# Expert outputs summed by VectorE alone, column-group sums kept in PSUM, a shorter last matmul, and later weight loads, in a token-embedding, RNN and mixture-of-experts kernel

## The chip, the cores and the metric

The kernel runs on one core of a Trainium2 chip. The metric is the device time of one execution in microseconds (us). The profile shows five engines: PE (TensorE; PE for matmuls, PEld for weight loads), DVE (VectorE), ACT (ScalarE), POOL (GpSimd) and SP (SyncE, here only a DMA queue).

## The reference

The input is 8 sequences of 256 token ids. Three stages follow each other, with a residual connection around the second and the third:

```python
# token stage: 9 neighbouring embedding rows of 64 per token, one matrix
gathered = emb[clip(x[..., None] + arange(-4, 5), 0, 50256)]
h = einsum('btkh,ohk->bto', gathered, W) + b                  # (8, 256, 64)
# two recurrent layers of width 256 over the 256 time steps, batch 8
def _rnn_layer(inp, W_ih, W_hh, b_ih, b_hh):
    pre = inp @ W_ih.T + (b_ih + b_hh)
    step: h = tanh(pre[t] + h @ W_hh.T)
h = h + (rnn(rnn(layernorm(h))) @ fc_w.T + fc_b)
# mixture of experts, 8 experts, the best 2 of each token
tokens = layernorm(h)
rw, re = top_k(softmax(tokens @ router_w.T), 2); rw /= rw.sum
out = tokens + sum_e combine[:, e] * (gelu(tokens @ w1[e] + b1[e]) @ w2[e] + b2[e])
result = h + out
```

## The kernel before

Time is cut into 16 tiles of 16 steps, 128 tokens each (16 steps by 8 sequences). A period `i` runs 16 recurrence steps `s` of layer 0 on tile `i`, and, 9 steps behind (`LAG`), those of layer 1; beside them it carries one stage of three other tiles: stage `a` on tile i+1 (gather, transpose, convolution, layer norm, transpose), stage `f1` on tile i-1 (output matrix of the RNN, layer norm) and stage `f2` on tile i-2 (router, experts, output). Periods -1, 0, 1 and 2 and the last four are written out, 3 to 13 are a loop. Each engine's list is in this fixed order; `filler(i, has, s, b)` puts the side work into the gaps, at half step (s, b), b = 0 behind layer 0's part of the step, b = 1 behind layer 1's. TensorE counts half steps as w = 2s + b.

One step of one layer is a ring over three engines. TensorE runs `recurrent`: 12 bf16 matmuls (2 halves of the state, 2 of the output, 3 parts of the weight) over 24 columns, three groups of 8. The moving operand is broadcast twice, so each writes 48 columns, the second 24 into unused columns of the bank (`twice`). DVE sums the three groups (`add_groups`, L415) into `z` in SBUF, ACT takes the tanh (L316), and DVE splits the fp32 state into three bf16 parts (L424, L427), which releases the layer's next `recurrent`. In a step DVE's order is: first split of layer 1, sum of layer 0, second split of layer 1, filler (s,0), both splits of layer 0, sum of layer 1, filler (s,1).

The parts that the change touches:

- Stage f2: DVE multiplies the eight expert outputs by the tokens' shares in four operations of 128 columns (L498) at (13,0), (14,0), (14,1), (15,0). POOL then sums 256, 128, 64 and 64 columns (L287, L289, L291, L295), and SP stores the tile.
- Stage a: at (8,0) ACT copies the convolution's result out of PSUM (L334, `h_now`); at (8,1) DVE takes statistics of the copy (L436).
- Start: SP issues all loads without a wait between them, large ones (`wih1`, `whh1`, `w1`, `w2`) too; POOL issues the gather of tile 0 as soon as the ids are ready (L235). `fc_sb`, `fcb_sb` come by ACT's queue.
- Biases of layer 1 are split by DVE in period 0 (`prepare_late`), expert biases by POOL in period 0 (`split_b2`, L245 to L254, 65 partitions by 512).
- `keep_clock` (L548) issues matmuls on zeros: 48 at the start, 7 a half step where one layer runs alone, and the numbers of `KEEP_APART` at single half steps.

## Time and profile before

| | |
|---|---|
| median of 3 runs | 442.25 us (441.67 to 443.74) |
| the profiled execution, own time | 440.94 us |
| its span | 439.1 us |
| mean granted TensorE clock | 0.952 |
| busy | PE 380.2, PEld 331.1, DVE 308.3, ACT 142.7, POOL 100.4 us |

The span runs from the first to the last instruction; the execution's own time is 1.8 us longer. A row of the timeline gives the start and the duration in us, the engine, the line of the kernel and the operation; "out<-in" are tiles, then partitions x elements and the count. What stands in brackets is idle time before it and what ended it. Busy time is an average over the span and doesn't say what the end waits for.

### The profile page before, as it was taken

Reading aid. Unit: us, or ns where it says so; the run is one execution under the profiler, and the core shown is the slowest. Engines: PE = TensorE matmul, PEld = TensorE weight load, DVE = VectorE, ACT = ScalarE, POOL = GpSimd, SP = SyncE. Lnnn points to the kernel's source line nnn. Section 1 sums busy time; section 2 is a strip of 40 time slices with the busy share of each in tenths; the row PEclk is TensorE's granted clock in tenths of the full one; section 3 lists DMA queues with packets and bytes.
Section 4 is the critical chain, followed back from the end, with each engine's and each line's share of the span. In section 5 each row is a group of like instructions: output and inputs, shape, how many; then the busy total and the mean of one; then the engine's idle time right before and its main releaser. Section 6 shows DMA issues by size and latency. Waiting matters only on the chain.

```text
span 439.1 us, 19432 instructions
## 1 busy us (share of the span) xinstructions
PE 380.2 (87%) x7498; PEld 331.1 (75%) x7498; DVE 308.3 (70%) x1890; ACT 142.7 (33%) x690; POOL 100.4 (23%) x227
## 2 busy tenths in 40 slices
PE   4877989989989898989898998989898989988784
PEld 4876877868778786878787777868786868777673
DVE  2366575787777777787878777777778787777533
ACT  1112232333333343434333333334343434333111
POOL 2263021122131222221211313122222121120203
PEclk9687696899999999999999999999999999999889
DMA  7110010101001000000010100000010100000000
GB/s 214 28 28 2 1 31 2 30 3 33 4 3 27 3 27 3 27 3 27 0 30 0 28 2 3 27 3 27 3 27 0 30 0 6 2 6 4 4 1 6
DMA packets 6748, 7.75 MB, mean 18 GB/s; under 512 B 4216, under 2 KB 5371, under 8 KB 6716
## 3 DMA queue, kind: packets, MB, share of 16 engines
q0 software_dynamic: 1280, 4.72, 3.9%
q1 hardware_dynamic: 4364, 2.32, 2.0%
q8 instruction: 23, 0.38, 0.4%
q10 hardware_dynamic: 1072, 0.26, 0.3%
q14 instruction: 9, 0.07, 0.1%
HBM read 6.77 MB, written 0.52 MB: 17 GB/s over the span
## 4 chain that ended last, share of the span: by engine, by line
PE 52%; DVE 30%; ACT 9%; issue 6%; DMA 2%; POOL 0%; POOLq 0%; DVEq 0%; ACTq 0%
PE pre L573 30%; DVE z L415 12%; DVE hid L427 9%; ACT hid L316 8%; DVE hid L424 7%; PE pre L585 4%; PE pre L579 4%; PE bank_u L606 4%; PE bank_a L593 3%; PE pre L548 3%; PE bank_u L610 2%; DVE y_sc L498 2%; DMA window<-in_table,row_now 1%; PE bank_t L598 1%; ACT xT L337 1%
## 5 line engine op out<-in xcount | busy, mean ns | idle before, releaser
L573 PE MATMUL pre<-hid,whh 128*128 128x48 bf16 x6144 | 247.2, 186 | 43.9 <-DVE hid L427 33.5
L573 PEld LDWEIGHTS pre<-hid,whh 128*128 128x128 bf16 x6144 | 197.0, 98 | 89.7 <-DVE hid L427 80.9
L316 ACT ACTIVATE hid<-z 128x16 f32<-128x16 f32 x512 | 110.7, 216 | 266.9 <-DVE z L415 266.9
L424 DVE TENSOR_TENSOR hid<-hid 128x16 f32<-128x16 f32 x512 | 90.7, 177 | 79.5 <-ACT hid L316 61.8
L415 DVE TENSOR_REDUCE z<-pre 128x16 f32<-128x48 f32 x512 | 105.6, 206 | 15.8 <-PE pre L573 14.2
L427 DVE TENSOR_TENSOR hid<-hid 128x16 f32<-128x16 f32 x512 | 97.9, 191 | 9.1
L585 PE MATMUL pre<-hid,wih_sb 128*128 128x64 f32 x256 | 49.3, 297 | 0.6 <-DVE hid L427 0.6
L585 PEld LDWEIGHTS pre<-hid,wih_sb 128*128 128x128 f32 x256 | 38.0, 200 | 0.7 <-DVE hid L427 0.7
L593 PE MATMUL bank_a<-conv_sb,winT 128*128 128x64 f32 x160 | 32.0, 289 | 0.0
L606 PE MATMUL bank_u<-x2T,w_sb 128*128 128x128 f32 x128 | 29.1, 313 | 0.0
L610 PE MATMUL bank_u<-w_sb,act 128*128 128x128 f32 x128 | 28.3, 310 | 0.0
L579 PE MATMUL pre<-xT,wih_sb 128*128 128x64 f32 x128 | 24.6, 297 | 1.8
L593 PEld LDWEIGHTS bank_a<-conv_sb,winT 128*128 128x128 f32 x160 | 25.4, 204 | 0.0
L548 PE MATMUL pre<-zeros 128*128 128x128 bf16 x262 | 24.9, 261 | 0.0
L287 POOL TENSOR_TENSOR y<-y_sc 128x256 f32<-128x256 f32 x16 | 11.6, 722 | 54.5 <-DVE y_sc L498 54.5
L548 PEld LDWEIGHTS pre<-zeros 128*128 128x128 bf16 x262 | 22.5, 124 | 0.2
L280 POOL TENSOR_SCALAR ve<-mv 128x1 f32<-128x1 f32 x16 | 3.5, 217 | 80.1 <-DVE mv L456 80.1
L272 POOL TENSOR_TENSOR h_all<-h_now,fcb_sb 128x64 f32 (+1 forms) x16 | 5.0, 311 | 73.3 <-ACT h_now L334 73.3
L579 PEld LDWEIGHTS pre<-xT,wih_sb 128*128 128x128 f32 x128 | 18.6, 197 | 3.6 <-ACT xT L337 3.6
L235 POOL DMA_INDIRECT window<-in_table,row_now x16 | 17.6, 1097 | 14.2 <-issue 14.2
L498 DVE TENSOR_TENSOR y_sc<-bank_u,comb 128x128 f32<-128x128 f32 x64 | 17.7, 282 | 4.1 <-PE bank_u L610 4.1
L598 PE MATMUL bank_t<-id_sb,window 128*128 128x128 f32 x64 | 19.6, 315 | 0.0
(83 smaller groups left out, 308.8 us busy)
## 6 DMA issues: line engine op xcount, KB each, us to landing
whh<-in_whh SPq DMA_DIRECT2D x2, 256.0 KB, 3.2
w_sb<-in_w SPq DMA_DIRECT2D x2, 256.0 KB
out<-o_sb SPq DMA_DIRECT2D x16, 32.0 KB, 1.8
wih_sb<-in_wih SPq DMA_DIRECT2D x1, 256.0 KB
window<-in_table,row_now POOLq DMA_INDIRECT x16, 3.6
conv_sb<-in_conv_w ACTq DMA_DIRECT2D x1, 160.0 KB, 2.6
b_f<-in_b SPq DMA_DIRECT2D x1, 130.0 KB
wih_sb<-in_wih SPq DMA_DIRECT2D x1, 128.0 KB
```

What stands on the lines that cost most here:

```text
L316: nc.scalar.activation(hid[l][:, :, 0, home(l, slot), :], z[l][:], ACT.Tanh).then_inc(tanh_done[l], 1)
L415: nc.vector.tensor_reduce(z[l][:], pre_v[l][slot // SUB][:, :, slot % SUB, :].rearrange("p m (c b) -> p m b c", c=PARTS), axis=AX.X, op=AL ...
L424: nc.vector.tensor_tensor(h[:, :, 1, :], h[:, :, 0, :], hi(h[:, :, 0, :]), ALU.subtract).then_inc(rest_done[l], 1)
L427: nc.vector.tensor_tensor(h[:, :, 2, :], h[:, :, 1, :], hi(h[:, :, 1, :]), ALU.subtract).then_inc(state_ready[l], 1)
L498: nc.vector.tensor_tensor(y_sc[:, 2 * g:2 * g + 2, :], y_ps[:, 2 * g:2 * g + 2, :], comb[:, 2 * g:2 * g + 2].unsqueeze(2).to_broadcast([TO ...
L548: mm(dst, zeros[:], zeros[:], start=False, stop=False, skip_group_check=True)
L573: last = mm(dst, w, moving, start=False, stop=(k == KT - 1 and p == PARTS - 1), skip_group_check=True)
L579: mm(pre_v[0][j][:, m, :, 0:BATCH], wih0_sb[:, m * 128:m * 128 + 128], xT[:, j * SUB * BATCH:(j + 1) * SUB * BATCH], start=(m == 0), stop= ...
L585: mm(dst, wih1_sb[:, k * HID + m * 128:k * HID + m * 128 + 128], hid[0][:, k, 0, j * SUB:(j + 1) * SUB, :], start=(m == 0 and k == 0), sto ...
L593: return mm(h_ps, winT[:, f, :], conv_sb[:, f, :], start=(f == FT - 1), stop=(f == FT - 2))
L606: return mm(u_ps[:, g, :], w1_sb[:, g * 128:(g + 1) * 128], x2T[:], start=True, stop=True)
L610: return mm(bank_u[:, g * 128:(g + 1) * 128], act[:, g, :], w2_sb[:, g, :], start=False, stop=True, skip_group_check=True)
```

## The change

- **Experts.** DVE weighs and sums alone: per expert one operation of 64 columns that multiplies by the share (a pointer scalar) and adds to one of two running sums, two at each of (13,0), (14,0), (14,1), (15,0), and one addition at (15,1). POOL's four sums go.
- **Sums in PSUM.** `z` moves from SBUF into unused columns of the bank that holds the products.
- **Short last matmul.** The twelfth matmul of `recurrent` writes 24 columns, not 48.
- **Stage a.** DVE takes the statistics straight from PSUM; ACT's copy at (8,0) now waits for them (`st1a`), though DVE takes them only at (8,1), behind layer 1's sum.
- **Loads.** SP waits for the first gather before `whh1`, `wih1`, `fc_w`, `w1`, `w2`, `router`, `expert_no`. The identity comes by ACT's queue first. Biases come as 8 rows, are split by DVE before the main loop in five small operations, and moved into place by six DMAs.
- **Clock keeping.** 64 instead of 48 matmuls at the start; other counts in `KEEP_APART`; three in each of ten half steps of periods 0 and 1 (`THIN`).
- Several waits that other waits imply are dropped; layer 1's wait for `h1_saved` moves one half step forward on ACT.

```diff
             sp.dma_start(ids_sb[:], ids).then_inc(ld_ids, 16)
-            sp.dma_start(id_sb[:], ident).then_inc(ld_conv, 16)
             sp.dma_start(wih0_sb[:], wih0).then_inc(ld_bias, 16)
             sp.dma_start(b_tmp[D:D + 1, :], bhh0).then_inc(ld_bias, 16)
             sp.dma_start(whh_sb[0][:, 0, :].rearrange("p (k m) -> p k m", k=KT),
                          whh0.rearrange("(k p) m -> p k m", p=128)).then_inc(ld_rnn0, 16)
-            sp.dma_start(wih1_sb[:].rearrange("p (k m) -> p k m", k=KT),
-                         wih1.rearrange("(k p) m -> p k m", p=128)).then_inc(ld_rnn1, 16)
+            sp.dma_start(rows_f[:, 0, 0:HID // EXPERTS], bih1).then_inc(ld_rows, 16)
+            sp.dma_start(rows_f[:, 0, HID // EXPERTS:ROW], b2).then_inc(ld_rows, 16)
+            sp.dma_start(rows_tmp[:], bhh1).then_inc(ld_rows, 16)
+            sp.dma_start(fcb_sb[:], fc_b).then_inc(ld_fcb, 16)
+            sp.wait_ge(gathered, 16)
             sp.dma_start(whh_sb[1][:, 0, :].rearrange("p (k m) -> p k m", k=KT),
                          whh1.rearrange("(k p) m -> p k m", p=128)).then_inc(ld_rnn1, 16)
-            sp.dma_start(bias1[:, 0, :], bih1).then_inc(ld_rnn1, 16)
-            sp.dma_start(b1_tmp[:], bhh1).then_inc(ld_rnn1, 16)
+            sp.dma_start(wih1_sb[:].rearrange("p (k m) -> p k m", k=KT),
+                         wih1.rearrange("(k p) m -> p k m", p=128)).then_inc(ld_wih1, 16)
+            sp.dma_start(fc_sb[:], fc_w.rearrange("(k p) d -> p k d", p=128)).then_inc(ld_moe, 16)
             sp.dma_start(w1_sb[:], w1).then_inc(ld_moe, 16)
             sp.dma_start(w2_sb[:], w2).then_inc(ld_moe, 16)
-            sp.dma_start(b2_f[:, 0, :], b2).then_inc(ld_moe, 16)
             sp.dma_start(router_sb[:], router).then_inc(ld_moe, 16)
             sp.dma_start(eno_sb[:], expert_no).then_inc(ld_moe, 16)
...
+            sp.wait_ge(rows_split, 1)
+            for p in range(PARTS):
+                sp.dma_start(bias1_sb[p:p + 1, :], rows_b[:, p, 0:HID // EXPERTS]).then_inc(rows_moved, 16)
+                sp.dma_start(b2_sb[p:p + 1, :], rows_b[:, p, HID // EXPERTS:ROW]).then_inc(rows_moved, 16)
 
...
             def body(i, has):
                 if has["f1"]:
...
-                if isinstance(i, int) and i == 0:
-                    split_b2()
...
-
-                    pool.wait_ge(ysc_done, PAIRS * (t + 1))
-                    nc.gpsimd.tensor_tensor(y4[:], y_sc[:, 0:4, :], y_sc[:, 4:8, :], ALU.add).then_inc(half_done, 1)
-                    pool.wait_ge(half_done, t + 1)
-                    nc.gpsimd.tensor_tensor(y2[:], y4[:, 0:2, :], y4[:, 2:4, :], ALU.add).then_inc(quarter_done, 1)
...
-                    nc.gpsimd.tensor_tensor(o_sb[:], y1[:], hx[:], ALU.add).then_inc(o_done, 1)
...
+            ac.dma_start(id_sb[:], ident).then_inc(ld_conv, 16)
             ac.dma_start(conv_sb[:], conv_w.rearrange("(f p) d -> p f d", p=128)).then_inc(ld_conv, 16)
-            ac.dma_start(fc_sb[:], fc_w.rearrange("(k p) d -> p k d", p=128)).then_inc(ld_conv, 16)
-            ac.dma_start(fcb_sb[:], fc_b).then_inc(ld_fcb, 16)
...
-                nc.scalar.activation(hid[l][:, :, 0, home(l, slot), :], z[l][:], ACT.Tanh).then_inc(tanh_done[l], 1)
+                nc.scalar.activation(hid[l][:, :, 0, home(l, slot), :], z[l][slot // SUB], ACT.Tanh).then_inc(tanh_done[l], 1)
...
+                if at == (LAG - 1, 1) and has["f1"]:
+                    ac.wait_ge(h1_saved, i)
...
                     if at == (8, 0):
-                        ac.wait_ge(conv_done, t + 1)
-                        reach(ac, h_saved, t)
-                        reach(ac, xn_done, t)
+                        ac.wait_ge(st1a, t + 1)
                         nc.scalar.copy(h_now[:], h_ps).then_inc(h_sb, 1)
...
-                        if s == LAG and has["f1"]:
-                            ac.wait_ge(h1_saved, i)
                         tanh(1, i, s, (s - LAG) % STEPS)
...
-            def prepare_late(s):
-
-                if s == 0:
-                    nc.vector.tensor_tensor(bias1[:, 0, :], bias1[:, 0, :], b1_tmp[:], ALU.add).then_inc(bias_done, 1)
...
-                    dve.wait_ge(bias_done, s)
-                    nc.vector.tensor_tensor(bias1[:, s, :], bias1[:, s - 1, :], hi(bias1[:, s - 1, :]), ALU.subtract).then_inc(bias_done, 1)
...
-                    p = s - 3
-                    dve.wait_ge(bias_done, PARTS)
-                    nc.vector.tensor_copy(bias1_sb[32 * p:32 * p + 1, :], hi(bias1[32 * p:32 * p + 1, p, :])).then_inc(bias_done, 1)
...
+            def split_rows():
+
+                dve.wait_ge(ld_rows, 48)
+                first = rows_f[:, 0, 0:HID // EXPERTS]
+                nc.vector.tensor_tensor(first, first, rows_tmp[:], ALU.add).then_inc(rows_own, 1)
+                for p in (1, 2):
+                    dve.wait_ge(rows_own, p)
+                    nc.vector.tensor_tensor(rows_f[:, p, :], rows_f[:, p - 1, :], hi(rows_f[:, p - 1, :]), ALU.subtract).then_inc(rows_own, 1)
+                dve.wait_ge(rows_own, 3)
+                nc.vector.tensor_copy(rows_b[:], hi(rows_f[:])).then_inc(rows_split, 1)
+
+            split_rows()
...
                 dve.wait_ge(prod_done[l], count(l, i, s))
                 nc.vector.tensor_reduce(
-                    z[l][:], pre_v[l][slot // SUB][:, :, slot % SUB, :].rearrange("p m (c b) -> p m b c", c=PARTS),
+                    z[l][slot // SUB], pre_v[l][slot // SUB][:, :, slot % SUB, :].rearrange("p m (c b) -> p m b c", c=PARTS),
                     axis=AX.X, op=ALU.add).then_inc(sum_done[l], 1)
...
                     if at == (8, 1):
-                        dve.wait_ge(h_sb, t + 1)
-                        reach(dve, xn_done, t)
-                        nc.vector.bn_stats(stats1[:], h_now[:]).then_inc(st1a, 1)
+                        dve.wait_ge(conv_done, t + 1)
+                        nc.vector.bn_stats(stats1[:], h_ps).then_inc(st1a, 1)
...
                     if at == (10, 1):
+                        dve.wait_ge(h_sb, t + 1)
                         dve.wait_ge(rs1_done, t + 1)
-                        reach(dve, xT_t, t)
                         nc.vector.tensor_scalar(xn[:, 0:D], h_now[:], mv1[:, 0:1], rs1[:], ALU.subtract, ALU.mult).then_inc(xn_done, 1)
...
                         dve.wait_ge(fc_done, t + 1)
-                        reach(dve, hx_done, t)
-                        dve.wait_ge(h_saved, t + 1)
                         nc.vector.tensor_tensor(h2[:], fc_ps, h_all[:, bass.ds(t * D, D)], ALU.add).then_inc(h2_done, 1)
...
-                    if at in ((13, 0), (14, 0), (14, 1), (15, 0)):
-                        g = ((13, 0), (14, 0), (14, 1), (15, 0)).index(at)
-                        if g == 0:
-                            dve.wait_ge(y_done, t + 1)
-                            dve.wait_ge(comb_done, t + 1)
-                            reach(dve, half_done, t)
-                        nc.vector.tensor_tensor(y_sc[:, 2 * g:2 * g + 2, :], y_ps[:, 2 * g:2 * g + 2, :],
-                                                comb[:, 2 * g:2 * g + 2].unsqueeze(2).to_broadcast([TOK, 2, D]),
-                                                ALU.mult).then_inc(ysc_done, 1)
+                    if at in WEIGH:
+                        n = WEIGH.index(at)
+                        for e in (2 * n, 2 * n + 1) if n < PAIRS else ():
+                            if e == 0:
+                                dve.wait_ge(y_done, t + 1)
+                                dve.wait_ge(comb_done, t + 1)
+                                dve.wait_ge(hx_done, t + 1)
+                            if e > 1:
+                                dve.wait_ge(y_sum, EXPERTS * t + e - 1)
+                            share_e, y_e, total = comb[:, e:e + 1], y_ps[:, e, :], (y_even, y_odd)[e % 2]
+                            if e == 1:
+                                ins = nc.vector.tensor_scalar(total[:], y_e, share_e, None, ALU.mult)
+                            else:
+                                ins = nc.vector.scalar_tensor_tensor(total[:], y_e, share_e, hx[:] if e == 0 else total[:], ALU.mult, ALU.add)
+                            ins.then_inc(y_sum, 1)
+                        if n == PAIRS:
+                            dve.wait_ge(y_sum, EXPERTS * (t + 1))
+                            reach(dve, stored, 16 * t)
+                            nc.vector.tensor_tensor(o_sb[:], y_even[:], y_odd[:], ALU.add).then_inc(o_done, 1)
...
-                    dve.wait_ge(ld_rnn1, 64)
+                    dve.wait_ge(ld_rnn1, 16)
...
-            KEEP_APART = {(-1, 7): 12, (-1, 15): 28, (-1, 26): 4,
-                          (TILES, 20): 24, (TILES, 30): 4, (TILES + 1, 12): 16}
-            KEEP_START = 48
+            KEEP_THIN = 3
+            THIN = {0: (18, 19, 20, 21, 22, 23, 24, 25, 30, 31), 1: (4, 9, 10, 11, 12, 21, 22, 24, 25, 31)}
+
+            KEEP_APART = {(-1, 15): 16, (-1, 26): 4, (TILES, 20): 20, (TILES, 30): 4, (TILES + 1, 12): 6}
+            KEEP_START = 64
...
             keep_clock(0, 0, KEEP_START)
-            pe.wait_ge(ld_conv, 48)
+            pe.wait_ge(ld_conv, 32)
...
+                            if k == KT - 1 and m == KT - 1 and p == PARTS - 1:
+                                dst, moving = pre_v[l][slot // SUB][:, m, slot % SUB, :], hi(hid[l][:, k, :, home(l, prev), :])
...
                             pe.wait_ge(split1, 1)
-                            pe.wait_ge(bias_done, 2 * PARTS)
+                            pe.wait_ge(ld_wih1, 16)
+                            pe.wait_ge(rows_moved, 16 * 2 * PARTS)
...
+                        if isinstance(i, int) and i == 1:
+                            pe.wait_ge(ld_moe, 16 * 5)
...
+                elif isinstance(i, int) and w in THIN.get(i, ()):
+                    keep_clock(0, s, KEEP_THIN)
```

## Rows read from the trace of the kernel before

**Rows 1.** The page, span in 40 slices: the granted clock, in tenths.

```profile
PEclk9687696899999999999999999999999999999889
```

**Rows 2.** Timeline of POOL: its copy of layer 1's states in periods 1, 3 and 8.

```profile
49.88 0.29 POOL L261 COPY hid<-hid 128x128 f32<-128x128 f32 x1 [12.34 <-ACT hid L316]
...
100.66 0.29 POOL L261 COPY hid<-hid 128x128 f32<-128x128 f32 x1 [0.36 <-ACT hid L316]
...
220.47 0.29 POOL L261 COPY hid<-hid 128x128 f32<-128x128 f32 x1 [0.23 <-ACT hid L316]
```

**Rows 3.** Timeline, period 7: one step of layer 1, from matmuls to matmuls.

```profile
204.21 0.47 PE L573 MATMUL pre<-hid,whh 128*128 128x48 bf16 x12
...
204.72 0.21 DVE L415 TENSOR_REDUCE z<-pre 128x16 f32<-128x48 f32 x1
...
204.97 0.22 ACT L316 ACTIVATE hid<-z 128x16 f32<-128x16 f32 x1 [0.64 <-DVE z L415]
...
205.22 0.17 DVE L424 TENSOR_TENSOR hid<-hid 128x16 f32<-128x16 f32 x1 [0.21 <-ACT hid L316]
...
205.66 0.48 PE L573 MATMUL pre<-hid,whh 128*128 128x48 bf16 x12
```

**Rows 4.** Chain of work that ended last, period 7, a step full of side work.

```profile
203.22 0.31 PE bank_u L606 x2
```

**Rows 5.** Timeline, end of period 7: POOL's first sum and a split of VectorE.

```profile
217.60 0.72 POOL L287 TENSOR_TENSOR y<-y_sc 128x256 f32<-128x256 f32 x1 [3.53 <-DVE y_sc L498]
217.74 0.62 DVE L427 TENSOR_TENSOR hid<-hid 128x16 f32<-128x16 f32 x1
```

**Rows 6.** Timeline, period 0: the same split beside POOL's work on the expert biases.

```profile
26.06 1.82 DVE L427 TENSOR_TENSOR hid<-hid 128x16 f32<-128x16 f32 x1
26.80 1.05 POOL L245 TENSOR_TENSOR b_f<-b_f 65x512 f32<-65x512 f32 x1
```

**Rows 7.** Groups by line: busy us, mean ns of one, idle before.

```profile
L316 ACT ACTIVATE hid<-z 128x16 f32<-128x16 f32 x512 | 110.7, 216 | 266.9 <-DVE z L415 266.9
L415 DVE TENSOR_REDUCE z<-pre 128x16 f32<-128x48 f32 x512 | 105.6, 206 | 15.8 <-PE pre L573 14.2
...
L342 ACT COPY x2T<-bank_f 128x128 f32<-128x128 f32 x16 | 4.0, 248 | 5.7 <-PE bank_f L714 5.7
...
L334 ACT COPY h_now<-bank_a 128x64 f32<-128x64 f32 x16 | 3.3, 208 | 2.8 <-PE bank_a L593 2.8
```

**Rows 8.** Timeline, the last two periods, DVE and POOL.

```profile
429.27 0.68 DVE L498 TENSOR_TENSOR y_sc<-bank_u,comb 128x128 f32<-128x128 f32 x3
...
431.92 0.29 DVE L485 TENSOR_SCALAR c<-eno_sb,top_f,share 128x8 f32<-128x8 f32 x1
432.12 0.28 DVE L487 TENSOR_SCALAR c<-eno_sb,top_f,share 128x8 f32<-128x8 f32 x1
...
433.72 0.88 DVE L498 TENSOR_TENSOR y_sc<-bank_u,comb 128x128 f32<-128x128 f32 x4 [1.12 <-PE bank_u L610]
...
436.42 0.32 POOL L295 TENSOR_TENSOR o_sb<-y,hx 128x64 f32<-128x64 f32 x1
```

**Rows 9.** Timeline, period 7, s = 8: sum, statistics and tanh of layer 1.

```profile
207.62 0.21 DVE L415 TENSOR_REDUCE z<-pre 128x16 f32<-128x48 f32 x1
...
207.81 0.23 DVE L436 BATCH_NORM_STATS2 stats<-h_now 128x6 f32<-128x64 f32 x1
207.86 0.22 ACT L316 ACTIVATE hid<-z 128x16 f32<-128x16 f32 x1 [0.49 <-DVE z L415]
```

**Rows 10.** Chain of work that ended last, the start: start us, us, what.

```profile
4.47 6.16 DMA window<-in_table,row_now
...
12.92 2.13 PE bank_a L593 x10
15.05 2.99 PE pre L548 x28
```

**Rows 11.** The page, DMA issues: the gathers, median us from issue to landing.

```profile
window<-in_table,row_now POOLq DMA_INDIRECT x16, 3.6
```

More of the change, by code:

```diff
@@ L29 @@
 FT = (WIN + 127) // 128
-ROWS3 = 32 * (PARTS - 1) + 1
+ROW = HID // EXPERTS + D
 PAIRS = EXPERTS // 2
 EPS = 1e-5
+USED = KT * SUB * PARTS * BATCH
+Z = USED + 2 * PARTS * BATCH
 def hi(ap):
@@ L90, in build @@
         hid = [sb(f"hid{l}", [128, KT, PARTS, STEPS + SUB * l, BATCH]) for l in range(2)]
-        z = [sb(f"z{l}", [128, KT, BATCH]) for l in range(2)]
         h2 = sb("h2", [TOK, D])
@@ L114, in build @@
         pre_v = [[p[:, 0:KT * SUB * 24].rearrange("p (m s c) -> p m s c", m=KT, s=SUB) for p in pl] for pl in pre]
+        z = [[p[:, Z:Z + KT * BATCH].rearrange("p (m b) -> p m b", m=KT) for p in pl] for pl in pre]
         winT_ps = bank_t[:, :].rearrange("p (f t) -> p f t", t=TOK)
@@ L372, in _ @@
             nc.vector.memset(bias1_sb[:], 0.0)
+            nc.vector.memset(b2_sb[:], 0.0)
             nc.vector.memset(ones[:], 1.0).then_inc(init_done, 1)
@@ L657, in filler @@
                     if w == 21:
-                        if isinstance(i, int) and i == 2:
-                            pe.wait_ge(b2_ready, 1)
                         pe.wait_ge(act_done, PAIRS * (t + 1))
@@ L752, in rows @@
     return full
-def thrice(row):
-    return rows((ROWS3, row.shape[1]), *((32 * p, row) for p in range(PARTS)))
 def kernel(**inputs):
```

61 lines of the change are left out of this document (15 added, 46 removed).

## Prediction

> **What bounds the kernel now.** I read the busy shares first, then the chain of work that ended last, then the timeline of one whole period, then the start and the end. The busy shares name PE, but the timeline of a step shows a ring: the matmuls start at 204.21, the sum at 204.72, the tanh at 204.97, the first split at 205.22, the next matmuls at 205.66 [rows 3]. That is 1.45 us: 0.51 for PE, 0.25 for the sum, 0.25 for the tanh, 0.44 for the two splits. Both layers run such a ring, half a step apart, on the same engines in fixed order. I count about 12 of 16 steps in a period as held by the rings; in the others (s = 3 to 5 and 8, with the expert and convolution matmuls) the chain runs through PE alone, as in its piece of 0.31 [rows 4]. A steady period takes (220.47 - 100.66)/5 = 23.96 us [rows 2], against 16 x 1.445 = 23.1 for bare rings. The largest piece of the difference stands at its end: the second split takes 0.62 instead of 0.17 us and ends at 218.36, just after POOL's sum of 256 columns, 217.60 to 218.32 [rows 5]. The same split took 1.82 us in period 0 and ended at 27.88, when POOL's work on the expert biases had ended at 27.85 [rows 6]. So a POOL operation on SBUF holds up VectorE's operation with two SBUF inputs. Last, the clock is low in parts of slices 2 to 8 [rows 1], and the periods 1 and 2 took 50.78 us together [rows 2], 2.9 over two steady ones.
>
> **The steady period, part by part.** All times per period.
>
> *POOL's sums go.* The split returns from 0.62 to 0.17: -0.45. Behind it stand both layers' matmuls of the next step, so all of it is on the path.
>
> *VectorE weighs alone.* The nearest rows for the new operations: four multiplications of 128 columns take 0.88, of which the last 0.28, so one starts each 0.20 [rows 8]. The step from 48 to 128 columns costs 0.28 - 0.206 [rows 7, 8], 0.9 ns a column, so 64 columns would start each 0.14. Two operations with two pointer scalars on 8 columns start 0.20 apart [rows 8]; for so few columns I expect 0.07 without pointers, so one pointer costs about 0.06. Estimate for the new one: 0.20 each, 0.40 for the two of a half step; bounds 0.28 (pointers free) and 0.46. Before, such a slot was one operation, 0.20 of occupation, in a gap of 0.28 while the tanh runs (0.216 and its hand-over); with a faster tanh the gap is 0.25. At (13,0), (14,0) and (15,0) layer 0's first split is thus 0.15 late each time; at (14,1) the gap is wider, 0.06. The final addition at (15,1) fits its gap. Sum +0.5 (0 to 0.7): layer 0's splits come before layer 1's sum on VectorE and before its matmuls on PE, so both rings move.
>
> *The statistics at s = 8.* ACT's list has tanh of layer 0, the copy `h_now`, tanh of layer 1. The copy now waits for statistics that VectorE takes only after layer 1's sum. Before: sum at 207.62, statistics 207.81, tanh 207.86 [rows 9]. After: statistics 0.12 behind the sum, their 0.22, hand-over 0.03, then the copy, behind which ACT can start the tanh some 0.12 later: the tanh comes 0.49 after the sum, not 0.24. Behind this tanh wait layer 1's split, and behind that, on VectorE, layer 0's next sum: both rings are late by +0.25 (0.2 to 0.35). Nothing hides it. Layer 1's tanh at s = 9 loses a separate wait instruction in front: -0.06.
>
> *z in PSUM.* ACT took 248 ns for 128 columns and 208 for 64 out of PSUM [rows 7]; 0.63 to 0.83 ns a column gives 168 to 178 for 16, and tanh instead of copy a dozen more: 180 to 190, against 216 for the tanh out of SBUF [rows 7]. So -0.03 a step. VectorE's write to PSUM has no row. Its reads from there are no dearer: the sum reads 48 columns in 206 ns [rows 7], the split 16 from SBUF in 170 [rows 3], 1.1 ns a column. I take 0 for the write, bounds -0.02 and +0.06 (what ACT's two memories differ by, doubled).
>
> ACT and VectorE differ here in the Trainium skill too. "Perfetto Trace Analysis", section Optimizing Scalar/DVE Operations, gives an access overhead of about 93 ns for ScalarE on SBUF and 51 on PSUM, 60 for VectorE on SBUF and 125 on PSUM. By its figures, as an estimate, the tanh would gain 42 ns and the sum's write lose 65, 23 ns lost a step, and this part of the change would slow the ring. For ScalarE the rows point the same way; for VectorE they show no difference on reads.
>
> *The short matmul.* Twelve matmuls take 0.47 [rows 3], 39 ns each for 48 columns; at 2.4 GHz 24 columns fewer end the last 10 ns earlier. So -0.01 a step.
>
> The two give -0.04 on 12 steps: -0.48 (bounds -0.7 and +0.5). Sum of the steady period: -0.45 + 0.5 + 0.25 - 0.06 - 0.48 = **-0.24**, for periods 2 to 15, 14 x 0.24 = **-3.4 us**. Period 1 has no f2 stage: -0.3.
>
> **The start.** The first gather took 6.16 us to land [rows 10], the median one 3.6 [rows 11], since the large loads share the DMA engines with it. With these behind it I take 3.8: -2.4 (bounds 0 and -2.6). The five late loads are then issued behind SP's wait; `whh1` comes first, some 4 us after about 8.3, and is needed at about 12.5 by VectorE's split behind the layer norm. From landing to the convolution's start 2.3 us pass (10.63 to 12.92 [rows 10]), part of it the 12 keep-clock matmuls that go: -0.6. The convolution took 2.13 for ten matmuls [rows 10] in a stretch where the clock is low; it fell there after PE had idled through the gather. With 64 matmuls at the start that idling shrinks from 5 us to 1, so I expect about 1.4: -0.7. Then 28 keep-clock matmuls took 2.99 [rows 10]; with 16, the statistics chain sets the pace, about 2.0: -1.0. Sum -4.7, at most -5.3. The moved rows are small (8 partitions), and their six DMAs go out before the first store.
>
> **Periods 0 to 2.** From the end of the keep-clock matmuls (18.04 [rows 10], recurrence about 1 later) to about 47.5 (2.4 before 49.88 [rows 2]) period 0 takes 28.4 us, 5.3 over sixteen steps of 1.445. The stall makes 1.82 - 0.17 = 1.65 of it [rows 6] and goes for sure; POOL works on these biases for some 9 us, and I put its other holds at 1.3; the rest is clock. `THIN` puts three matmuls into half steps where one takes 0.056 at the high clock, in gaps of 0.25, hence at no cost. I expect -4.3 (bounds -3 and -5.3). Periods 1 and 2 hold 2.9 of low clock [rows 2] and 0.4 more, as period 1 has no expert stage: -2.3 (0 to -3.3).
>
> **The end.** POOL's last chain ran from 433.72 through 436.42 + 0.32 = 436.74 [rows 8]. Now eight operations at 0.20, the last ending 0.3 after its start, and an addition of 0.22: 433.72 + 1.4 + 0.35 + 0.22 = 435.7, -1.0. Four keep-clock matmuls fewer at period 16 at the low clock: -0.4; more work of VectorE before the last router step: +0.3. No stall into period 16 and no low clock after it: -0.8. Eight steps of one layer: -0.3. Sum -2.2.
>
> **Sum.** -3.4 - 0.3 - 4.7 - 4.3 - 2.3 - 2.2 = -17.2, from the profiled execution's 440.94: 423.7. That execution is 1.3 below the median, so I predict **424.5 us**.
>
> **Rivals.**
> - *The sum's write to PSUM is dear.* +0.07 instead of -0.03 on 12 steps adds 1.2 a period, but the rings and PE cover some: 15 x 0.7 = +10, **435**. For it: no row shows such a write, and VectorE has only been seen to read this memory. Against: that row. The skill's figures above say the same.
> - *The start and the clock don't change as meant*: the gather lands no sooner, or the low stretches remain. The start keeps 2.5 to 4 of its 4.7, periods 1 and 2 their 2.3: **431**. For it: the clock depends on how densely PE works, and the new counts are only some tenths of a microsecond a step. Against: the stall and the idling, after which it fell, are gone.
> - *The short matmul and the thinner PE cost the clock in the steady periods (slower).* The clock is at 9 in slices 9 to 37 [rows 1], while period 1, without expert matmuls, lost it in part. The digits 7, 6, 9, 6, 8 of slices 4 to 8 [rows 1] make about 24 us at the lower of its two levels (1.2 against 2.4 GHz), and these periods lost 3.3: 14% of the time spent there. The saving of 17 is eaten once 17/0.14 = 120 us, five periods, run at the low clock; half of the steady ones, 160 us, would cost 22: **447**; all of them **468**. Against: the step itself loses only 24 of 576 columns.
> - *VectorE's new work and the wait at s = 8 hide better than I think* (pointers free): 0.5 less a period: **417**.
>
> **How the numbers follow.** Forecast (419 to 429) 0.55; dear write (429 to 437) 0.13; start or clock (428 to 434) 0.14; hidden better (412 to 419) 0.10; clock lost in steady periods (438 to 470) 0.08. The range 414 to 435 leaves out the last and the edges of two, 0.15 in all. A measurement of this kernel can tell 0.5%, 2.2 us, from no change: faster 0.91, same 0.02, slower 0.07.
>
> **What would show it.** L427 near 0.17 at the period's end; tanh at s = 8 about 0.5 after the sum; split at (14,0) late by 0.15; the new operations 0.20 apart; tanh near 0.185 and the sum still 0.206; landing of the first gather below 4.2; the clock at 9 in slices 2 to 8. I would be wrong if the sum's row grew past 0.24, if the low clock appeared in the steady periods, or if L261's copies lay as far apart as before.

## The result, and the profile after

The changed kernel takes 423.52 us (median of 4 runs, 420.05 to 425.32) against 441.96 before (median of 4, 436.31 to 443.74); the ratio is 0.961, 95% interval 0.950 to 0.973. The forecast was 424.5, range 414 to 435. Its profiled execution took 425.32 us, span 423.5, mean granted clock 0.963 (before 0.952).

The page's clock in 40 slices, which answers to [rows 1]:

```profile
PEclk9999999999999999879999999859999999989699
```

The chain of work that ended last, at the start (start us, us, what), which answers to [rows 10]:

```profile
4.30 3.68 DMA window<-in_table,row_now
...
12.74 0.34 PE bank_a L671
```

The clock is at 9 from the first slice to the sixteenth. The first gather lands after 3.68 us instead of 6.16. PE's transposition of the normed tokens starts at 12.74; before, the keep-clock matmuls in front of it ended at 18.04. But slices 17, 18, 26 and 27, in steady periods, now read 8, 7, 8 and 5, and slices 36 and 38 read 8 and 6, where the kernel before had nines up to slice 37.

The timeline of POOL, the copy of layer 1's states in periods 1, 3, 5 and 6, answers to [rows 2]:

```profile
38.41 0.29 POOL L251 COPY hid<-hid 128x128 f32<-128x128 f32 x1 [9.95 <-ACT hid L290]
...
85.04 0.29 POOL L251 COPY hid<-hid 128x128 f32<-128x128 f32 x1 [1.28 <-ACT hid L290]
...
132.28 0.29 POOL L251 COPY hid<-hid 128x128 f32<-128x128 f32 x1 [1.39 <-ACT hid L290]
...
155.88 0.29 POOL L251 COPY hid<-hid 128x128 f32<-128x128 f32 x1 [1.39 <-ACT hid L290]
```

The same copy in period 16, the kernel before first, then the changed one:

```profile
411.82 0.29 POOL L261 COPY hid<-hid 128x128 f32<-128x128 f32 x1 [0.52 <-ACT hid L316]
```

```profile
398.79 0.29 POOL L251 COPY hid<-hid 128x128 f32<-128x128 f32 x1 [1.45 <-ACT hid L290]
```

These copies cut both executions into stretches:

| stretch | before, us | after, us | difference | forecast |
|---|---|---|---|---|
| start, to the transposition | 18.04 | 12.74 | -5.3 | -4.7 |
| from there to period 1's copy | 31.84 | 25.67 | -6.2 | -4.3 |
| periods 1 and 2 | 50.78 | 46.63 | -4.2 | -2.8 |
| periods 3 to 15 | 311.16 | 313.75 | **+2.6** | **-3.1** |
| the rest of the span | 27.28 | 24.71 | -2.6 | -2.2 |
| sum | 439.1 | 423.5 | -15.6 | -17.2 |

A steady period at the full clock takes 155.88 - 132.28 = 23.60 us, where the one of before took 23.91 (POOL's copies at 148.75 and 172.66): the parts' sum has the right sign and size. What undid it is seen in the view of stretches (PE, PEld, DVE, ACT, POOL busy, then the clock, the DMA share and GB/s): one steady period at the full clock, one with a low stretch.

```profile
132.30:155.90 23.60, 21.39 (x453) 18.64 (x454) 18.87 (x124) 7.80 (x43) 3.77 (x10) 1.00 0.05 14
276.40:303.50 27.10, 25.26 (x462) 22.74 (x460) 19.03 (x124) 7.79 (x43) 3.73 (x9) 0.81 0.04 12
```

With nearly the same matmuls (453 and 462 records), the second takes 3.5 us more at a mean clock of 0.81. Thirteen periods at 23.60 would be 306.8 us; 313.75 were taken, so low stretches cost 7 us here. That is the profiled execution, 425.32 us; for the other three only the mean clock is known.

Further places, each by the timeline. At s = 8 (answers to [rows 9]):

```profile
119.53 0.22 DVE L389 TENSOR_REDUCE pre<-pre 128x16 f32<-128x48 f32 x1
...
119.91 0.21 ACT L308 COPY h_now<-bank_a 128x64 f32<-128x64 f32 x1 [0.80 <-DVE stats L411]
120.02 0.19 ACT L290 ACTIVATE hid<-pre 128x16 f32<-128x16 f32 x1
```

Layer 1's tanh starts 0.49 us after its sum, behind the copy that waits for the statistics; it was 0.24. At s = 13:

```profile
126.32 0.28 DVE L475 SCALAR_TENSOR_TENSOR y_even<-bank_u,comb,hx 128x64 f32<-128x64 f32 x1
126.36 0.18 ACT L290 ACTIVATE hid<-pre 128x16 f32<-128x16 f32 x1 [0.42 <-DVE pre L389]
...
126.52 0.28 DVE L473 TENSOR_SCALAR y_odd<-bank_u,comb 128x64 f32<-128x64 f32 x1
126.71 0.17 DVE L400 TENSOR_TENSOR hid<-hid 128x16 f32<-128x16 f32 x1
```

The two expert operations start 0.20 apart, the split at 126.71, though the tanh ended at 126.54: with the hand-over of 0.03 seen elsewhere it is 0.14 late. At the end of the period, where VectorE goes back to the start of the loop:

```profile
130.29 0.18 ACT L290 ACTIVATE hid<-pre 128x16 f32<-128x16 f32 x1 [0.70 <-DVE pre L389]
...
130.73 0.19 DVE L400 TENSOR_TENSOR hid<-hid 128x16 f32<-128x16 f32 x1 [0.31 <-ACT hid L290]
```

The tanh ended at 130.47 and VectorE was idle, yet the first split of the next period comes 0.23 late. The same split is 0.21 to 0.27 late at each of the ten turns of the loop, and at most 0.01 late where no turn follows, at the ends of periods 2, 13, 14 and 15 (396.98 behind a tanh that ended at 396.95). Before the change it was on time at the turns too, behind a tanh that POOL's hold had already made late. The tail (answers to [rows 8]):

```profile
419.17 0.28 DVE L475 SCALAR_TENSOR_TENSOR y_even<-bank_u,comb,hx 128x64 f32<-128x64 f32 x1 [1.22 <-PE bank_u L590]
...
420.83 0.23 DVE L480 TENSOR_TENSOR o_sb<-y_even,y_odd 128x64 f32<-128x64 f32 x1
```

From the first expert operation to the end of the output 1.89 us, where POOL's chain took 3.02. The groups by line (busy us, mean ns of one), answering to [rows 7]:

```profile
L389 DVE TENSOR_REDUCE pre<-pre 128x16 f32<-128x48 f32 x512 | 110.3, 215 | 19.1 <-PE pre L553 16.9
L290 ACT ACTIVATE hid<-pre 128x16 f32<-128x16 f32 x512 | 93.9, 183 | 263.2 <-DVE pre L389 263.2
```

The tanh went from 216 to 183 ns, the sum from 206 to 215.

In the experiments below, an execution that took over 1.5% longer than the fastest of the same kernel (one each of e7, e8, e10 and e12, and some of the kernel before) is left out of the ratio and kept in the median.

### The profile page after: what moved, and what is told of

Its sections match the earlier page's. It is cut to its first block, busy times and chain, and to the rows that moved or that the text cites. A ratio compares the mean times of both kernels' runs of the same rounds, so it can differ in the third digit from the quotient of the medians.

```text
span 423.5 us, 19470 instructions
## 1 busy us (share of the span) xinstructions
PE 374.8 (89%) x7521; PEld 328.6 (78%) x7536; DVE 310.6 (73%) x1969; ACT 126.9 (30%) x690; POOL 61.2 (14%) x155
## 4 chain that ended last, share of the span: by engine, by line
PE 45%; DVE 38%; ACT 8%; issue 7%; DMA 1%; POOL 0%; POOLq 0%; ACTq 0%; DVEq 0%
PE pre L553 28%; DVE pre L389 13%; DVE hid L403 9%; DVE hid L400 8%; ACT hid L290 8%; PE bank_u L586 4%; DVE y_even L475 3%; PE pre L565 3%; PE bank_a L573 2%; PE bank_u L590 2%; DVE y_odd L475 2%; PE pre L559 2%; PE bank_t L578 1%; PE pre L526 1%; DMA window<-in_table,row_now 1%
## 5 line engine op out<-in xcount | busy, mean ns | idle before, releaser
L553 PE MATMUL pre<-hid,whh 128*128 128x48 bf16 (+1 forms) x6144 | 241.6, 185 | 38.4 <-DVE hid L403 28.5
L290 ACT ACTIVATE hid<-pre 128x16 f32<-128x16 f32 x512 | 93.9, 183 | 263.2 <-DVE pre L389 263.2
L400 DVE TENSOR_TENSOR hid<-hid 128x16 f32<-128x16 f32 x512 | 90.2, 176 | 70.2 <-ACT hid L290 59.4
L389 DVE TENSOR_REDUCE pre<-pre 128x16 f32<-128x48 f32 x512 | 110.3, 215 | 19.1 <-PE pre L553 16.9
L403 DVE TENSOR_TENSOR hid<-hid 128x16 f32<-128x16 f32 x512 | 88.7, 173 | 9.1
L586 PE MATMUL bank_u<-x2T,w_sb 128*128 128x128 f32 x128 | 31.0, 330 | 0.1
L526 PE MATMUL pre<-zeros 128*128 128x128 bf16 x300 | 27.3, 239 | 0.0
L586 PEld LDWEIGHTS bank_u<-x2T,w_sb 128*128 128x128 f32 x128 | 20.2, 201 | 0.2 <-DVE y_odd L475 0.2
L590 PEld LDWEIGHTS bank_u<-w_sb,act 128*128 128x128 f32 x128 | 18.8, 189 | 0.1
L325 ACT ACTIVATE act<-bank_u 128x128 f32<-128x128 f32 x64 | 17.2, 276 | 0.0
```

Of the source, the lines that this page charges most:

```text
L290: nc.scalar.activation(hid[l][:, :, 0, home(l, slot), :], z[l][slot // SUB], ACT.Tanh).then_inc(tanh_done[l], 1)
L389: nc.vector.tensor_reduce(z[l][slot // SUB], pre_v[l][slot // SUB][:, :, slot % SUB, :].rearrange("p m (c b) -> p m b c", c=PARTS), axis=A ...
L400: nc.vector.tensor_tensor(h[:, :, 1, :], h[:, :, 0, :], hi(h[:, :, 0, :]), ALU.subtract).then_inc(rest_done[l], 1)
L403: nc.vector.tensor_tensor(h[:, :, 2, :], h[:, :, 1, :], hi(h[:, :, 1, :]), ALU.subtract).then_inc(state_ready[l], 1)
L526: mm(dst, zeros[:], zeros[:], start=False, stop=False, skip_group_check=True)
L553: last = mm(dst, w, moving, start=False, stop=(k == KT - 1 and p == PARTS - 1), skip_group_check=True)
```

## The experiments

The time of one execution varies with the clock: the four runs of the changed kernel have mean clocks of 0.963, 0.970, 0.986 and 0.966 and take 425.3, 422.8, 420.1 and 424.2 us. So small effects are read from the profile, as the distance of POOL's copies in periods 5 and 6, which every profile below passed at the full clock; 23.60 is the changed kernel's. e7, e8 and e10, whose edits lie outside of these periods, gave 23.62, 23.63 and 23.60, so differences of about 0.03 can't be told. The times are medians, each with its ratio to runs of the kernel before on the same chip.

| run | edit to the changed kernel | time, us | ratio (95%) | steady period, us |
|---|---|---|---|---|
| e1 | z in SBUF | 424.9 | 0.960 (0.955 to 0.964) | 23.81 |
| e2 | long last matmul | 420.5 | 0.952 (0.947 to 0.957) | 23.79 |
| e3 | copy behind the tanh | 416.0 | 0.940 (0.937 to 0.944) | 23.33 |
| e4 | experts as before | 424.4 | 0.959 (0.953 to 0.965) | 23.68 |
| e5 | experts spread | 417.3 | 0.947 (0.942 to 0.952) | 23.53 |
| e6 | e3 and e5 together | 412.9 | 0.937 (0.934 to 0.941) | 23.26 |
| e7 | no wait for the gather | 426.8 | 0.967 (0.961 to 0.973) | 23.62 |
| e8 | no thin matmuls | 434.3 | 0.981 (0.976 to 0.987) | 23.63 |
| e9 | e8 and long last matmul | 427.8 | 0.972 (0.966 to 0.978) | 23.77 |
| e10 | POOL busy in period 0 | 424.0 | 0.958 (0.950 to 0.966) | 23.60 |
| e11 | e6, other slots | 413.4 | 0.937 (0.932 to 0.942) | 23.10 |
| e12 | waits back | 420.0 | 0.949 (0.944 to 0.955) | 23.67 |

### e1: z back in SBUF

```diff
-        z = [[p[:, Z:Z + KT * BATCH].rearrange("p (m b) -> p m b", m=KT) for p in pl] for pl in pre]
+        zt = [sb(f"z{l}", [128, KT, BATCH]) for l in range(2)]
+        z = [[t[:], t[:]] for t in zt]
```

> The changed kernel with z back in SBUF, all else the same. My theory (the ring gets shorter by what the tanh saves out of PSUM): the tanh row goes from 183 back to 216 ns, the sum from 215 to 206, the ring step of one layer from 1.41 to about 1.435 us, and a steady period at the full clock from 23.6 to 23.9 us; in all about +5 us, 428. Rival (the time is set by PE and the gain of z is hidden): the period stays at 23.6 and the time within 1 us of the changed kernel.

The groups by line, and POOL's copies in periods 5 and 6:

```profile
L291 ACT ACTIVATE hid<-z 128x16 f32<-128x16 f32 x512 | 110.7, 216 | 248.2 <-DVE z L390 248.2
L390 DVE TENSOR_REDUCE z<-pre 128x16 f32<-128x48 f32 x512 | 105.8, 207 | 15.0 <-PE pre L554 14.3
```

```profile
134.13 0.29 POOL L252 COPY hid<-hid 128x128 f32<-128x128 f32 x1 [1.41 <-ACT hid L291]
...
157.94 0.29 POOL L252 COPY hid<-hid 128x128 f32<-128x128 f32 x1 [1.42 <-ACT hid L291]
```

The rows came out as said, 216 and 207 ns, and the period is 0.21 longer, not 0.3. So z in PSUM does shorten the ring, by 33 - 9 = 24 ns a step; over 0.21 us that is some 9 of 16 steps.

### e2: the twelfth matmul on 48 columns

```diff
-                            if k == KT - 1 and m == KT - 1 and p == PARTS - 1:
-                                dst, moving = pre_v[l][slot // SUB][:, m, slot % SUB, :], hi(hid[l][:, k, :, home(l, prev), :])
```

> The changed kernel with the twelfth matmul again on 48 columns. The theory that the short matmul costs the clock in steady periods: no low stretch between 85 and 395 us, the periods all at 23.6 to 23.8 and the time about 4 us lower than the changed kernel, near 420. The theory that it only saves its 10 ns a step: low stretches remain as often as before and the time goes up by 2 us, to 426.

```profile
133.59 0.29 POOL L251 COPY hid<-hid 128x128 f32<-128x128 f32 x1 [1.40 <-ACT hid L290]
...
157.38 0.29 POOL L251 COPY hid<-hid 128x128 f32<-128x128 f32 x1 [1.40 <-ACT hid L290]
```

The period is 0.19 longer, 0.012 a step: that half of the second theory is shown. The first theory is not settled. The profile has no low stretch between 18 and 393 us, the mean clocks are 0.989, 0.995, 0.982 and 0.995, against 0.963 to 0.986, and the time is 3 us lower than the changed kernel's. But the intervals of the two ratios overlap, and kernels that keep the short matmul did the same: e1's profile has no low stretch between 18 and 368 us, e10's none between 94 and 376 with the changed kernel's own steady periods, and e12, which only adds waits, took 420.0 us at mean clocks of 0.971 to 1.000.

### e3: ACT's copy behind layer 1's tanh

```diff
-                    if at == (8, 0):
+                    if at == (8, 1):
                         ac.wait_ge(st1a, t + 1)
                         nc.scalar.copy(h_now[:], h_ps).then_inc(h_sb, 1)
```

> The changed kernel with ACT's copy of the convolution moved from (8,0) to (8,1), behind layer 1's tanh. My theory (this tanh waits 0.25 us for the statistics, and both rings with it): the tanh at s = 8 comes 0.24 after the sum, a steady period at the full clock falls from 23.6 to 23.35, the time by 3.5 us to 420. Rival (PE is busy in this step and hides the wait): period and time unchanged.

The timeline at s = 8, sum and tanh of layer 1, then the copies:

```profile
119.01 0.22 DVE L389 TENSOR_REDUCE pre<-pre 128x16 f32<-128x48 f32 x1
...
119.26 0.18 ACT L290 ACTIVATE hid<-pre 128x16 f32<-128x16 f32 x1 [0.66 <-DVE pre L389]
```

```profile
131.48 0.29 POOL L251 COPY hid<-hid 128x128 f32<-128x128 f32 x1 [1.39 <-ACT hid L290]
...
154.81 0.29 POOL L251 COPY hid<-hid 128x128 f32<-128x128 f32 x1 [1.39 <-ACT hid L290]
```

The tanh is back at 0.25 behind the sum and the period 0.27 shorter. The wait is real, and PE doesn't cover it: over the fourteen periods that have it, 0.27 each is 4 us. The time fell by 7.5 us rather than 3.5. The rest goes with a higher clock, mean 0.979 to 0.996 against 0.963 to 0.986; the profiled execution, the fastest of the five, has no low stretch between 19 and 411 us. Whether the edit or the spread between runs raised the clock isn't shown.

### e4: experts weighed and summed as before

```diff
-        y_even, y_odd = sb("y_even", [TOK, D]), sb("y_odd", [TOK, D])
+        y_sc = sb("y_sc", [TOK, EXPERTS, D])
+        y4, y2, y1 = sb("y4", [TOK, 4, D]), sb("y2", [TOK, 2, D]), sb("y1", [TOK, D])
...
+                        nc.vector.tensor_tensor(y_sc[:, 2 * g:2 * g + 2, :], y_ps[:, 2 * g:2 * g + 2, :],
+                                                comb[:, 2 * g:2 * g + 2].unsqueeze(2).to_broadcast([TOK, 2, D]),
+                                                ALU.mult).then_inc(ysc_done, 1)
```

> The changed kernel with the experts weighed and summed as before the change, by four operations on VectorE and four on GpSimd. My theory (the hold of 0.45 us that goes is paid back by 0.5 of later splits): the second split takes 0.6 us again at the period's end, the first splits at s = 13 to 15 stand 0.03 behind the tanh again, a steady period is the same within 0.1 us, the end 1 us longer, time +1. Rival (the experts on VectorE are a clear gain): the period grows by 0.4 us and the time by 6.

The second split of period 5's last step, and the copies:

```profile
130.73 0.65 DVE L418 TENSOR_TENSOR hid<-hid 128x16 f32<-128x16 f32 x1
```

```profile
133.47 0.29 POOL L253 COPY hid<-hid 128x128 f32<-128x128 f32 x1 [0.22 <-ACT hid L305]
...
157.15 0.29 POOL L253 COPY hid<-hid 128x128 f32<-128x128 f32 x1 [0.23 <-ACT hid L305]
```

The hold is back, 0.65 us for one split, and yet the period is only 0.08 longer. This part of the change gains nearly nothing in a period of the loop. One reason is in the profile: here the first split behind the turn of the loop is on time again, as before the change (its tanh comes late enough by the hold), where the changed kernel has it 0.23 late.

### e5, e6 and e11: the experts spread over more half steps

```diff
-            WEIGH = ((13, 0), (14, 0), (14, 1), (15, 0), (15, 1))
+            WEIGH = {(13, 0): (0,), (13, 1): (1,), (14, 0): (2,), (14, 1): (3, 4), (15, 0): (5,), (15, 1): (6, 7)}
...
+                    pool.wait_ge(y_sum, EXPERTS * (t + 1))
+                    reach(pool, stored, 16 * t)
+                    nc.gpsimd.tensor_tensor(o_sb[:], y_even[:], y_odd[:], ALU.add).then_inc(o_done, 1)
```

> The changed kernel with the eight expert operations spread over six half steps, one, one, one, two, one, two, from (13,0) to (15,1), and the last addition of the two sums on GpSimd. My theory (the second operation of a pair makes layer 0's split late by 0.15 us three times a period): the first splits at s = 13 to 15 stand 0.03 behind the tanh, the period at the full clock falls from 23.6 to 23.2, the time by 5 us to 418. Rival (layer 0's matmuls wait for PE there anyway): the period stays within 0.1 us of 23.6.

The timeline at the end of period 5, tanh and first split of layer 1, then the copies:

```profile
130.09 0.18 ACT L295 ACTIVATE hid<-pre 128x16 f32<-128x16 f32 x1 [0.67 <-DVE pre L394]
...
130.58 0.18 DVE L405 TENSOR_TENSOR hid<-hid 128x16 f32<-128x16 f32 x1
```

```profile
132.16 0.29 POOL L251 COPY hid<-hid 128x128 f32<-128x128 f32 x1 [0.76 <-ACT hid L295]
...
155.69 0.29 POOL L251 COPY hid<-hid 128x128 f32<-128x128 f32 x1 [0.76 <-ACT hid L295]
```

The last addition is now POOL's. The period fell by 0.07 only; my 0.4 was far off. Layer 0's splits at s = 13, 14 and 15 are on time, 0.40 less in sum, but layer 1's are 0.08 late at (13,1) and 0.05 at (14,1), and behind (15,1), where now two operations stand, the split starts at 130.58 after a tanh that ended at 130.27: 0.28 late. That last delay is mostly the turn of the loop: the changed kernel with one short addition there is 0.23 late, and at the end of period 13, which goes on without a turn, e5's split is only 0.05 late behind the same two operations. e6 adds e3's edit:

> The changed kernel with the spread expert operations and ACT's copy behind layer 1's tanh, both at once. If the two delays add up, as both rings are late after each, the period at the full clock is 23.6 - 0.28 - 0.4 = 22.9 us and the time 410. If one covers the other it is 23.2 and 414.

```profile
130.73 0.29 POOL L251 COPY hid<-hid 128x128 f32<-128x128 f32 x1 [0.76 <-ACT hid L295]
...
153.99 0.29 POOL L251 COPY hid<-hid 128x128 f32<-128x128 f32 x1 [0.76 <-ACT hid L295]
```

23.26: the two add up, -0.27 and -0.07. e11 puts two operations at (15,0) and one at (15,1):

```diff
-            WEIGH = ((13, 0), (14, 0), (14, 1), (15, 0), (15, 1))
+            WEIGH = {(13, 0): (0,), (13, 1): (1,), (14, 0): (2,), (14, 1): (3, 4), (15, 0): (5, 6), (15, 1): (7,)}
```

> As the version with spread expert operations and late copy, but with two operations at (15,0) and one at (15,1) instead of one and two. In that version the two of (15,1) made layer 1's first split of the next period 0.3 us late. If this slot is narrower than the others, the period at the full clock falls from 23.25 to 23.1 and the time by 2 us to 411; if PE sets the pace there, with the four fp32 matmuls of the next period's first half step, both stay.

```profile
130.94 0.29 POOL L251 COPY hid<-hid 128x128 f32<-128x128 f32 x1 [0.93 <-ACT hid L295]
...
154.04 0.29 POOL L251 COPY hid<-hid 128x128 f32<-128x128 f32 x1 [0.76 <-ACT hid L295]
```

Another 0.16, and it is made at the turn of the loop, where the split is now 0.13 late (though it lasts 0.33, beside POOL's addition): from period 13's copy to period 15's, with no turn between, e6 takes 46.13 us and e11 46.12. The median is the same as e6's, 413.4 and 412.9, with mean clocks of 0.981 to 1.000 and 0.981 to 0.995. Both beat the kernel before and the changed one.

### e7: no wait for the gather

```diff
-            sp.wait_ge(gathered, 16)
```

> The changed kernel without SP's wait for the first gather, so that the large loads go out before it lands. My theory (the gather shares the DMA engines with them): landing after 6 us instead of 3.7, the first transposition of the window 2 us later, and the copy of layer 1's states in period 1 at 40.5 instead of 38.4, time +2 to +3. Rival (the new order and smaller bias loads alone free the engines): landing within 0.5 us of 3.7.

The chain at the start, and the copy in period 1:

```profile
4.28 5.79 DMA window<-in_table,row_now
...
14.84 0.48 PE bank_a L670
```

```profile
41.46 0.29 POOL L250 COPY hid<-hid 128x128 f32<-128x128 f32 x1 [9.95 <-ACT hid L289]
```

5.79 us to land instead of 3.68, and the transposition at 14.84 instead of 12.74: 2.10 of the 5.3 us of the start come from this one wait. Period 1's copy is at 41.46 instead of 38.41. The 0.95 more arise behind the transposition, where this profile has a low clock from 12 to 20 us (mean 0.57).

### e8 and e9: no thin matmuls, then with the long last one

```diff
-                elif isinstance(i, int) and w in THIN.get(i, ()):
-                    keep_clock(0, s, KEEP_THIN)
```

> The changed kernel without the three matmuls on zeros in twenty half steps of periods 0 and 1. Theory one (these hold the clock): low stretches come back in periods 1 and 2, which take 49 to 50 us instead of 46.6, time +3. Theory two (the stalls that went were what cost the clock there): the clock stays at full in 30 to 85 us and the time within 1 us.

The page's clock, and the copies in periods 1 and 3:

```profile
PEclk9695975899889999999769999999998899988899
```

```profile
41.73 0.29 POOL L251 COPY hid<-hid 128x128 f32<-128x128 f32 x1 [12.10 <-ACT hid L290]
...
95.59 0.29 POOL L251 COPY hid<-hid 128x128 f32<-128x128 f32 x1 [1.27 <-ACT hid L290]
```

> The changed kernel without the thin matmuls on zeros of periods 0 and 1, and with the twelfth matmul on 48 columns again. Without the thin ones alone, the periods 1 and 2 took 53.9 us. If the short last matmul is what made the clock fall so far there (fewer columns in every step), the two periods take 50 us or less here, the steady periods show no low stretch, and the time is below 428. If the thin matmuls alone hold the clock in these periods and the columns of the last one are nothing, the two periods stay at 53 to 54 us and the time at 434.

```profile
41.30 0.29 POOL L251 COPY hid<-hid 128x128 f32<-128x128 f32 x1 [12.22 <-ACT hid L290]
...
91.11 0.29 POOL L251 COPY hid<-hid 128x128 f32<-128x128 f32 x1 [1.29 <-ACT hid L290]
```

Without the thin matmuls the periods 1 and 2 take 53.86 us, more than before the change (50.78) and 7.2 more than with them; with the long last matmul as well, 49.81, and its steady periods have no low stretch from 70 to 378 us. The 53.86 is of e8's profiled execution, 438.4 us where the others took 430.5 to 434.5, but the clocks of all say the same: e8's means are 0.908 to 0.932, e9's 0.953 to 0.964, the changed kernel's 0.963 to 0.986. So the matmuls on zeros hold the clock in these periods, and without them the short last one makes it fall further.

### e10: POOL busy in period 0

`busy_pool` is the eight operations of `split_b2`, on scratch tensors.

```diff
+                if isinstance(i, int) and i == 0:
+                    pool.wait_ge(ld_conv, 32)
+                    busy_pool()
```

> The changed kernel with the eight operations on 65 partitions by 512 columns, which split the expert biases on GpSimd before the change, put back in period 0 on scratch data that nothing reads. My theory (GpSimd on SBUF holds VectorE's operations with two SBUF inputs, 3 us in all, and the stall brings the clock down): one of VectorE's splits takes over 1 us, the copy of layer 1's states in period 1 comes 3 us later, at 41.5, and a low stretch follows near 30 us; time +3 to +5. Rival (the holds fall into gaps): the copy comes less than 0.5 us later.

The first of POOL's operations and the split beside it, then the copy in period 1:

```profile
21.98 1.05 POOL L253 TENSOR_TENSOR f_x<-f_x 65x512 f32<-65x512 f32 x1
...
22.34 0.73 DVE L421 TENSOR_TENSOR hid<-hid 128x16 f32<-128x16 f32 x1 [0.25 <-ACT hid L311]
```

```profile
41.49 0.29 POOL L269 COPY hid<-hid 128x128 f32<-128x128 f32 x1 [8.88 <-ACT hid L311]
```

The split began 0.36 us after POOL's operation and ended at 23.07, when that had ended at 23.03. The copy comes 3.08 later, near the 3 expected. Of this, 2.6 is the holds: six splits between 22 and 31 us last 0.31 to 0.88 us instead of 0.17. The rest goes with a low stretch from 14 to 18 us, ahead of POOL's work, which e2's and e3's profiles have too, with this copy at 39.05 and 38.97. No low stretch followed near 30 us in this profile; the time, 424.0, is within the changed kernel's spread. The hold is shown; that it must bring the clock down is refuted.

### e12: the dropped waits back

```diff
-                if at == (LAG - 1, 1) and has["f1"]:
-                    ac.wait_ge(h1_saved, i)
...
+                        if s == LAG and has["f1"]:
+                            ac.wait_ge(h1_saved, i)
...
+                        reach(dve, xT_t, t)
...
+                        reach(dve, hx_done, t)
+                        dve.wait_ge(h_saved, t + 1)
...
+                        reach(dve, x2T_t, t)
+                        reach(dve, hx_done, t)
```

> The changed kernel with the waits back that the change dropped on VectorE (at (10,1), (11,0) and (13,1)) and with ACT's wait for the saved states again in front of layer 1's tanh at s = 9. The four measured parts of the steady period (experts, statistics, z, short matmul) add up to 0.18 us less, and it became 0.31 shorter. My theory: these waits are the other 0.13, the period at the full clock goes from 23.60 to 23.7 or more, and the tanh at s = 9 stands 0.06 later behind its sum. Rival: they lie in gaps, the period stays at 23.60 and the 0.13 is overlap between the parts.

```profile
133.01 0.29 POOL L251 COPY hid<-hid 128x128 f32<-128x128 f32 x1 [1.39 <-ACT hid L290]
...
156.68 0.29 POOL L251 COPY hid<-hid 128x128 f32<-128x128 f32 x1 [1.40 <-ACT hid L290]
```

23.67: these waits are 0.07 of the period, not 0.13. The median, 420.0, is still 3.5 us below the changed kernel's, at mean clocks of 0.971 to 1.000: by so much the clock differs between runs without an edit that was meant to raise it.

## Why the prediction was right, point by point

**The sum for the steady period held, its terms less so.** By the runs that undo one part each (each measured term good to about 0.03):

| term | forecast, us | measured, us | by |
|---|---|---|---|
| z in PSUM | -0.36 | -0.21 | e1 |
| short last matmul | -0.12 | -0.19 | e2 |
| statistics before the tanh | +0.25 | +0.27 | e3 |
| experts on VectorE | +0.05 | -0.08 | e4 |
| waits | -0.06 | -0.07 | e12 |
| sum | -0.24 | -0.28 | |
| the whole change | | -0.31 | the copies |

- *z.* The tanh saved the 33 ns foreseen; the write to PSUM cost 9 ns, inside its bounds, where I took 0. I also let 12 steps gain; e1's 0.21 fits about 9. The dear-write rival is refuted. The Trainium skill ("Perfetto Trace Analysis", Optimizing Scalar/DVE Operations) gives its overheads per engine and memory, not per operand, and says that profiled durations show about twice as much. The 65 ns and 42 ns that I took from it left that out: the sum, which read PSUM before the change too, grew by 9 ns with its write there, and the tanh shrank by 33.
- *The short matmul* gave 0.19 a period, 12 ns a step if all sixteen steps gain, where I took 10 in twelve.
- *The statistics.* The delay, its place and its size came out as worked out: 0.49 after the sum, 0.27 a period.
- *The experts.* The hold of 0.45 goes and the new operations stand 0.20 apart, as said; layer 0's splits at (13,0), (14,0) and (15,0) are 0.14, 0.13 and 0.13 late, layer 1's at (14,1) 0.05, as worked out. The part gained 0.08 where +0.05 was forecast, and this nearness is luck, as two of its terms were off. That the late splits add up fully I took from fixed order alone; e5 took 0.40 of them away and gained 0.07. And the hold hid something that I didn't see: the first split behind each turn of the loop, 0.23 late once the hold is gone. e11 brought that to 0.13 and the period down by 0.16.
- *The start.* -5.3 against -4.7; 2.10 of it is the wait for the gather by e7; the landing itself fell by 2.48 (forecast -2.4).
- *Periods 0 to 2.* Too small: -6.2 and -4.2 against -4.3 and -2.8. The holds are worth 2.6 (e10), where I had 1.65 and 1.3. I took the thin matmuls' cost as nothing, which no run shows by itself, and credited much of the clock to the stalls that went; e8 shows that without the thin ones the clock is worse than before, 7.2 us in two periods of its profiled execution.
- *The end.* -2.6 against -2.2; POOL's chain gave 1.13 of it.

**The step that failed** is the one that multiplies the period's gain, "for periods 2 to 15, 14 x 0.24 = -3.4 us": it takes a full clock in the steady periods for granted. Periods 3 to 15 took 2.6 us more, 7 of it low clock. That was the third rival's event, which I gave 0.08 and thought of only as deciding the sign; it came in part. I should have priced a few low stretches into the forecast. Their price was also too low: 3.55 us in the period from 276.36 and 0.64 in the one before it, for 13.7 us at the low level (from the mean clocks), 0.31 a microsecond against my 0.14. That 0.14 is a slip. I divided the 3.3 us lost by periods 1 and 2 by all low time of slices 4 to 8, but half of that lies before period 1's copy. These are the two periods in the kernel before, in the view of stretches:

```profile
49.88:75.50 25.62, 22.80 (x439) 19.56 (x437) 16.41 (x104) 7.99 (x38) 3.82 (x9) 0.83 0.05 14
75.50:100.66 25.16, 23.11 (x463) 20.55 (x460) 18.79 (x119) 8.74 (x43) 5.65 (x14) 0.92 0.05 15
```

Mean clocks of 0.83 and 0.92 are 8.7 + 4.0 = 12.7 us at the low level, so the price was 0.26, near the 0.31. With it the saving of 17 us is eaten after 65 us at the low clock, not 120.

That the total came out right is luck in good part: the early gains were 3.9 us larger than forecast and the steady stretch 5.7 worse. The last step has a small slip of its own: 423.7 and the 1.3 by which the profiled execution lay below the median make 425.0, not 424.5.

What brings the clock down in the steady periods stays open. e2 and e3 ran at a higher mean clock than the changed kernel, but so did e12, whose edit only adds waits. Which low stretch comes when differs between executions of the same steady periods: at 176 to 186 and 272 to 288 us in the changed kernel's profile, at 250 to 260 in e7's, at none from 94 to 376 in e10's. Telling the edits apart would take many more executions of each. That fewer columns and missing zero matmuls lower the clock is shown for the first periods only (e8, e9). Left open too are what delays VectorE at the turn of the loop and why three late splits of layer 0 cost far less than their 0.40.

## What to carry to other kernels

A copy or wait placed in an in-order queue ahead of a critical operation costs what its source is late, even if the copy itself is not urgent: here moving it behind the tanh gave 0.27 us a period, 4 us in all, and the median fell by 7.5 of the best version's 10.6 us. When two layers share engines in a fixed order, undo one part at a time and compare periods at the full clock, not whole times, for the clock alone moved the time by 5 us between runs. And matmuls that compute nothing can be worth their place: here three in each of twenty half steps of the first periods were worth about 10 us of the median (434.3 without, 423.5 with), and without them the shorter last matmul cost more than it saved (434.3 against 427.8 us). And when a stall goes, look for a smaller one that it hid, at the turn of a loop above all.
